# Causal mask of two query groups: added by VectorE on the scores in PSUM, in place of TensorE products

## The diff under test

For groups 0 and 1, TensorE no longer writes the mask (0 or -30000, through an identity product) into the 128 diagonal columns of each score tile ahead of the score product. The score product starts its own accumulation, VectorE then adds the mask in place on PSUM, and the exponential waits for that addition (semaphore `s_pmk`). The addition of step k stands last in VectorE's work at the head of the step's slot, behind a mask or a head's output due in the same slot and ahead of the slot's own results.

```diff
@@ the counts of steps
+            if g_ < 2 and prs[-1] >= 4 * g_:
+                k_pm += 1
...
+        PMK.append(k_pm)
@@ tensor_prog, scores(k)
-            if k == 0:
-                g.wait_ge(s_cst2, 112)
             where = [1024 if gq == 0 else ui * 1024 for ui in range(len(prs))]
-            if gq < 2:
-
-                for c0, pr in zip(where, prs):
-                    if pr >= 4 * gq:
-                        for e in range(2):
-                            c = c0 + e * 512 + 128 * (pr - 4 * gq)
-                            g.matmul(psc[:, c:c + 128], ident[:], mn[:, e, :], start=True, stop=False,
-                                     skip_group_check=True)
             for c0, pr in zip(where, prs):
                 off = 128 * max(0, pr - 4 * gq)
                 for e in range(2):
                     ins = g.matmul(psc[:, c0 + e * 512 + off:c0 + e * 512 + 512],
                                    kb[H % 2][e * 64:e * 64 + 64, pr * 128:(pr + 1) * 128],
                                    qb[H % 2][e * 64:e * 64 + 64, off:512],
-                                   start=(gq >= 2 or pr < 4 * gq), stop=True, skip_group_check=True)
+                                   start=True, stop=True, skip_group_check=True)
             ins.then_inc(s_sc, 1)
@@ vector_prog
+        def score_mask(k):
+            gq, h, prs = steps[k]
+            if gq >= 2 or not prs or prs[-1] < 4 * gq:
+                return
+            if k == 0:
+                g.wait_ge(s_cst2, 112)
+            g.wait_ge(s_sc, ORD[k])
+            for ui, pr in enumerate(prs):
+                c0, off = 1024 if gq == 0 else ui * 1024, 128 * (pr - 4 * gq)
+                v = psc[:, c0:c0 + 1024].rearrange("p (e q) -> p e q", e=2)[:, :, off:off + 128]
+                ins = g.tensor_tensor(v, v, mn[:], ALU.add)
+            ins.then_inc(s_pmk, 1)
@@ vector_prog, attention(s_)
             for H in EVAC_AT.get(s_, ()):
                 head_out(H)
+            if s_ in STEP_AT:
+                score_mask(STEP_AT[s_])
@@ scalar_prog, exponentials(k)
-            g.wait_ge(s_sc, ORD[k])
+            if gq < 2 and prs[-1] >= 4 * gq:
+                g.wait_ge(s_pmk, PMK[k])
+            else:
+                g.wait_ge(s_sc, ORD[k])
```

More of the change, by code:

```diff
@@ L1027, in _build_ternary @@
     s_msk = sem("msk")
+    s_pmk = sem("pmk")
     s_av = sem("av")
@@ L1128, in _build_ternary @@
         steps += [(g_, -1, ())] * 2
-    ORD, MSK, HEAD_END, k_sc, k_mk = [], [], {}, 0, 0
+    ORD, MSK, PMK, HEAD_END, k_sc, k_mk, k_pm = [], [], [], {}, 0, 0, 0
     for k, (g_, h, prs) in enumerate(steps):
```

## What the kernel has to compute

```python
x = x + attention(layernorm(x))
x = x + ffn(layernorm(x))

# attention, per head
scores = einsum('bhqd,bhkd->bhqk', q, k) / 8
scores = where(tril, scores, finfo.min)
out = einsum('bhqk,bhkd->bhqd', softmax(scores), v)

# ffn
h = silu(x @ w1.T * s1) * (x @ w2.T * s2)
h = gelu(h @ h1.T * sh1)
h = gelu(h @ h2.T * sh2)
return h @ w3.T * s3
```

## Where the time went without the edit

| | |
|---|---|
| time, median of 3 | 3006.1 us (2997.11 to 3290.33) |
| the profiled execution | 2997.35 us, span 2995.8 us |
| PE busy | 2882.7 us (96%) |
| DVE busy | 1177.4 us (39%) |
| ACT busy | 1218.5 us (41%) |
| chain that ended last | PE 89%, DVE 2%, ACT 1% |
| 170 to 450 us (group 0): PE idle | 19.7 us |
| the mask products (L1456) | 256, from 173.6 to 1006.3 us |

### One profiled run, no edit

The page is one execution under the profiler, slowest core; times in us unless marked ns, Lnnn a source line. Parts: engine busy times, 40 slices in busy tenths (PEclk is TensorE's granted clock), DMA queues, the critical chain, the costliest instruction groups (busy, mean ns, idle before and its releaser), DMA issues.

```text
span 2995.8 us, 68059 instructions; the slowest of 8 cores (2974.8 to 2995.8 us)
## 1 busy us (share of the span) xinstructions
PE 2882.7 (96%) x25121; PEld 2078.2 (69%) x25218; DVE 1177.4 (39%) x2949; ACT 1218.5 (41%) x1225; POOL 813.5 (27%) x628
## 2 busy tenths in 40 slices
PE   4889999999999999999999999999999999999999
PEld 2445554588788744788888644788888744888885
DVE  3645553422422255333333354333333355333334
ACT  2345623344444234455555245566666411111110
POOL 3898987788788400000000000000000000000000
PEclk8999999999999999999999999999999999999999
DMA  9778765588788853566656743555565452555555
GB/s 251 237 227 234 213 204 167 168 226 237 225 224 230 229 181 96 136 161 160 159 161 160 221 139 86 143 153 156 156 160 157 142 188 78 144 152 151 152 152 179
DMA packets 348560, 523.70 MB, mean 175 GB/s; under 512 B 30928, under 2 KB 164304, under 8 KB 347216
## 3 DMA queue, kind: packets, MB, share of 16 engines
q1 hardware_dynamic: 322896, 422.73, 51.6%
q0 software_dynamic: 20736, 75.51, 7.8%
q10 hardware_dynamic: 4608, 21.10, 2.0%
HBM read 443.59 MB, written 75.63 MB: 173 GB/s over the span
## 4 chain that ended last, share of the span: by engine, by line
PE 89%; SPq 3%; DMA 3%; DVE 2%; issue 2%; ACT 1%; ACTq 0%; DVEq 0%; another core or an unknown queue 0%
PE pf L1537 53%; PE pf L1556 14%; PE pf L1594 6%; PE psc L1461 5%; PE pav L1434 4%; PE pf L1521 4%; PE pf L1516 2%; SPq L1204 1%; DMA ring<-yc 1%; DMA k_sp<-kst 1%; PE pn L1493 0%; PE psc L1456 0%; PE pt L1483 0%; DMA qb<-q_sp 0%; DVE opnd L1800 0%
## 5 line engine op out<-in xcount | busy, mean ns | idle before, releaser
L1537 PE MATMUL pf<-opnd,ring 128*128 128x256 bf16 x14336 | 1606.4, 273 | 7.3 <-DVE opnd L1805 4.5
L1537 PEld LDWEIGHTS pf<-opnd,ring 128*128 128x128 fp8e4 x14336 | 1383.9, 98 | 248.8 <-issue 90.6
L1969 ACT ACTIVATE ptb<-psc,mb 128x2048 bf16<-128x2048 f32 x192 | 377.7, 1967 | 297.5 <-PE psc L1461 296.6
L1556 PE MATMUL pf<-xn_fm,ring 128*128 128x512 bf16 x1986 | 446.9, 379 | 9.3 <-issue 3.2
L1556 PEld LDWEIGHTS pf<-xn_fm,ring 128*128 128x128 fp8e4 x2048 | 194.8, 98 | 254.8 <-issue 29.1
L1974 ACT ACTIVATE ptb<-psc,mb 128x1024 bf16<-128x1024 f32 (+3 forms) x256 | 192.8, 791 | 220.9 <-PE psc L1461 213.2
L2083 ACT ACTIVATE opnd<-cc,c_sh 128x512 bf16<-128x512 f32 x128 | 92.4, 722 | 296.4 <-DVE cc L1877 295.3
L1594 PE MATMUL pf<-ring,opnd 128*128 128x512 fp8e4 x896 | 200.5, 383 | 8.3 <-DMA ring<-yc 8.2
L1434 PEld LDWEIGHTS pav<-vb,ptb 128*128 128x128 bf16 x4352 | 179.7, 98 | 41.0 <-issue 16.4
L1434 PE MATMUL pav<-vb,ptb 128*128 128x65 bf16 x4352 | 191.4, 194 | 11.0 <-DVE xs L1704 5.7
L2105 ACT ACTIVATE th<-pf,s1h 128x512 f32<-128x512 f32 x128 | 88.0, 687 | 270.3 <-PE pf L1556 268.5
(11 more groups left out here) (92 smaller groups left out, 2079.3 us busy)
## 6 DMA issues: line engine op xcount, KB each, us to landing
ring<-hc SPq DMA_DIRECT2D x512, 256.0 KB, 3.9
ring<-hq SPq DMA_DIRECT2D x384, 256.0 KB, 3.7
qin<-hq POOLq DMA_DIRECT2D x64, 512.0 KB, 6.9
hc<-qsum POOLq DMA_DIRECT2D x64, 512.0 KB, 5.2
ring<-w SPq DMA_DIRECT2D x128, 256.0 KB, 2.8
ring<-yc SPq DMA_DIRECT2D x64, 256.0 KB, 6.4
xbuf<-x_kv ACTq DMA_DIRECT2D x24, 512.0 KB, 8.9
ring<-yq SPq DMA_DIRECT2D x48, 256.0 KB, 3.6
```

The lines of the kernel that those rows point to most:

```text
L1537: ins = g.matmul(pf[n % 3][:, 0:256], ring[r % NS][:, k * 128:(k + 1) * 128], opnd[:, slot(m, k), :], start=(k == 0), stop=(k == 15))
L1556: ins = g.matmul(pf[n % 3][:], ring[r % NS][:, (j * 8 + ic) * 128:(j * 8 + ic + 1) * 128], xn_fm0[:, ic, :], start=(ic == 0), stop=(ic == 7))
L1969: g.activation(buf[:], psc[:], AF.Exp, scale=0.125, bias=bias).then_inc(s_exp, 1)
```

## Forecast, written ahead of the run

TensorE was taken to set the time: projections in group 0, FFN in group 1. Loss 20 us against gain 15 gave about +5 us on a kernel near 3001: 3006 us predicted, range 2984 to 3030.

## On the chip

Change in run time: +0.75%.

The changed kernel takes 3023.34 us (median of 10, lowest 3021.88); the ratio to the kernel before is 1.0075, 95% interval 1.0061 to 1.0089, so about 22 us longer. (Some executions of either kernel fell into a slower state; they are in the medians but not in the ratios, so the ratios are what is compared.)

The account below looks back on a forecast made before the run.

Parts of the forecast that it names:

- Which engine sets the time, and the gain: TensorE, projections in group 0, FFN in group 1: 256 mask products removed at 0.06 us save 15 us.
- No loss in group 1: Group 1's steps stand four slots apart, so the added latency was expected to cost nothing there.
- The duration of the addition: VectorE's 128 additions on 128x256 f32 of PSUM: 0.42 us each by the nearest row, 54 us in all.
- The loss in group 0: Chain of scores, addition, exponential, next scores through one score buffer; about 27 of 64 steps in neighbouring slots; loss 20 us.
- behind a square in a K or Q slot: Group 0: addition waits behind the previous slot's square; 18 K and Q neighbours x 0.8 us of TensorE wait, 14 us.
- behind a head's output: Group 0: 6 us more where a head's output stands ahead of the addition on VectorE.
- only neighbouring K and Q slots matter: Group 0: the loss was counted from 18 K and Q neighbours among about 27 of 64 steps in neighbouring slots.
- The rival: Three output banks and existing waits absorb later exponentials; only removed products count, about 2990 us; no chance of its own.

## Review

### Why the prediction was right in its direction and wrong in its size

**Main cause.** Group 0's additions were issued behind VectorE's other work, while the exponential, and through the single score tensor the next scores on TensorE, waited for them. TensorE's waits for the exponential in group 0 went from 3.8 to 32.6 us (mean of the cores). TensorE's clock fell with such waits, to 1.2 GHz for 27.2 us of group 0 instead of 4.4 us. With the same 128 additions, group 0's only issued earlier in VectorE's order, the waits were 8.2 us, the time at 1.2 GHz 7.0 us, and the kernel took 0.9983 of the time before, instead of 1.0075.

**Which engine sets the time, and the gain.** The prediction said that TensorE's products are the critical work and that 256 removed mask products at 0.06 us are worth 15 us. This held: leaving out group 0's mask altogether shortened its stretch by 5.4 us, and group 1, where the addition is harmless, became 8.2 us shorter; together 13.6 us, 0.053 us for each product. (Two executions with the same code of group 0 took 275.5 and 277.0 us in it, so the 5.4 us are good to about 1.5.)

**No loss in group 1.** Predicted because its steps stand about four slots apart. Right: with the change in group 1 alone the kernel took 0.996 of the time before (0.9935 to 0.9984).

**The duration of the addition.** Predicted 0.42 us from a neighbouring operation of the same shape; measured 0.407 to 0.433 us in group 0.

**The loss in group 0: the step that failed.** The prediction named the mechanism (scores, addition, exponential, next scores, with one score buffer), but sized the loss at 20 us: 14 for additions that stand behind a square in a K or Q slot, 6 for those behind a head's output. With group 0's mask left out altogether its stretch took 270.1 us, so the measured loss is 309.5 - 270.1 = 39.4 us. Three orders of the addition divide it. All figures are us, means of the eight cores; TensorE runs the same instructions in all four kernels.

| addition issued | group 0's stretch | adds | waits for the exponential | all of TensorE's idle time | its busy time | at 1.2 GHz |
|---|---|---|---|---|---|---|
| none (no mask) | 270.1 | | 4.1 | 18.0 | 249.8 | 5.0 |
| ahead of all VectorE work of the slot before | 277.8 | 7.7 | 8.2 | 24.3 | 251.7 | 7.0 |
| behind its square or value tile | 285.3 | 7.5 | 15.1 | 31.7 | 252.2 | 7.4 |
| behind its copies, maxima and statistics and a head's output too | 309.5 | 24.2 | 32.6 | 46.9 | 261.2 | 27.2 |

So the bare addition in the chain costs 7.7 us, the square or value tile ahead of it 7.5, and the rest of the queue 24.2. In the trace of the changed kernel, core 2, what stood between the scores and the late exponential divides the 35.0 us of waits against the prediction's terms:

| behind | predicted | waits | us |
|---|---|---|---|
| squares or a value tile alone | 14 | 9 | 7.1 |
| a head's output (and squares) | 6 | 9 | 7.8 |
| layernorm statistics (and squares) | nothing | 5 | 12.3 |
| a copy of transposes or a maximum | nothing | 2 | 1.4 |
| ScalarE's own work after the addition (transfers issued, table loads) | nothing | 5 | 6.4 |

The last line is mostly not new: such waits came to 3.9 us in the kernel before. On the other cores the statistics' share is 10.0 to 12.5 us. The term that was missing in VectorE's queue is thus the layernorm statistics of later blocks, 0.68 us each, issued in pairs: one addition stood behind two squares and four statistics and began 3.92 us after its scores. With them goes the premise that only neighbouring K and Q slots matter: there were 30 waits, more than the 27 neighbouring steps, and the longest, 3.63 us, stood at the turn from K to V slots. The trace of the kernel before had this in reach, among VectorE's groups, 170 to 450 us, core 6:

```profile
L1618 DVE BATCH_NORM_STATS2 stats<-xbuf 128x6 f32<-128x512 f32 x17 | 11.5, 676 | 0.0
L1617 DVE BATCH_NORM_STATS2 stats<-xbuf 128x6 f32<-128x512 f32 x16 | 10.9, 683 | 0.0
```

They count as busy time of an engine with room to spare, but they are also a queue ahead of something that TensorE will wait for.

**A term that was missing altogether.** TensorE's clock fell with long waits: after 3.49 us of waiting, eight V products took 3.60 us at a granted clock of 0.50 (the level of 1.2 GHz), where 1.90 is usual. Over group 0 the mean of a product, in ns (the last figure before the idle time), was in the kernel before, core 6, 200 to 425 us:

```profile
L1521 PE MATMUL pf<-xn_fm,wqk_bf 128*128 128x512 bf16 x299 | 71.8, 380 | 1.2 <-issue 0.8
L1516 PE MATMUL pf<-wv_bf,xn_fm 128*128 128x512 bf16 x248 | 58.7, 380 | 0.7 <-issue 0.6
```

and in the kernel after, core 2, 200 to 452 us:

```profile
L1515 PE MATMUL pf<-xn_fm,wqk_bf 128*128 128x512 bf16 x320 | 77.1, 386 | 0.0
L1510 PE MATMUL pf<-wv_bf,xn_fm 128*128 128x512 bf16 x256 | 63.6, 396 | 0.0
```

The size of the term is in the two outer lines of the table of orders: for the same instructions TensorE was busy 261.2 - 249.8 = 11.4 us longer, with 27.2 - 5.0 = 22.2 us more at half the clock; by an estimate, half of those 22.2 us, 11.1, is what the lower level costs. The other part of the loss is idle time, 46.9 - 18.0 = 28.9 us; the two come to 40.3, within 1 us of the 39.4. The Trainium skill, in "TensorE: Matmul & The Clock Gate", in the section on the clock gate, says that the default state is throttled and that activity releases the throttle; by that rule a wait of this kind is paid for twice, and the trace agrees: the clock fell within the wait, and the products behind it ran at 0.50.

**How much of the direction was luck.** The prediction set 20 us of loss against 15 of gain. The two kinds of wait that it priced measured 7.1 + 7.8 = 14.9 us in core 2's trace, about as much as the gain of 13.6. What made the kernel clearly slower are the statistics and the clock, which it had at nothing. That an addition in this chain can cost more than it gains was reasoned; that it does so here was in part luck.

**The rival.** The prediction's other side, that the three output banks and the waits already there absorb the later exponentials, would have given 2990 us. For the changed kernel it fell (with the additions issued first it came near, 2994.84 us): the output banks let the projections' evacuations lag, but nothing buffers the scores, which have one tensor.

### What to carry to other kernels

An operation moved to an idle-looking engine can cost, besides its own duration, whatever its new queue holds ahead of it; if the bottleneck engine waits for it through a single buffer, list everything that the receiving engine's program issues between the moment the input is ready and the operation, statistics and copies of other stages included. The place in the order is a free parameter: here it moved the same change from 0.75% slower to 0.17% faster. In group 1, where the steps stand about four slots apart, the same move was a gain without such care.

### What the runs showed of the hardware

- The added mask, a VectorE operation of 128x256 with one operand in PSUM and one in SBUF, took 0.407 to 0.433 us in every one of group 0's 64 steps (core 2), 49 of which overlapped a sum on GpSimd. An operation of the same shape with both operands in SBUF, put in its place in another run, took 0.398 to 6.869 us, median 1.435 (core 4): 0.398 to 0.426 in the 17 steps without such an overlap, median 2.42 in the 47 with one. The timeline of that run:

```profile
202.74 0.41 DVE L1694 TENSOR_TENSOR mkb<-bvbb,mkb 128x256 bf16<-128x256 f32 x1
...
205.74 2.02 POOL L1407 TENSOR_TENSOR qsum<-qin 128x1024 fp8e4<-128x1024 fp8e4 x1
...
206.77 3.23 DVE L1694 TENSOR_TENSOR mkb<-bvbb,mkb 128x256 bf16<-128x256 f32 x1
...
207.70 2.01 POOL L1409 TENSOR_TENSOR qsum<-qsum,qin 128x1024 fp8e4<-128x1024 fp8e4 x1
```

At 202.74 GpSimd was issuing transfers and the operation took 0.41 us; at 206.77 GpSimd was in its sums, and it took 3.23 us, to 210.00, just after the end of the second sum at 209.71. The Trainium skill, in "SBUF — State Buffer", section "Who interferes with whom", says that a VectorE instruction with at most one SBUF input, outside the two-port modes, does not contend with GpSimd; the additions agree, with one SBUF input and 0.42 us beside GpSimd's sums as without. The two operations differ in their output and arithmetic too, so no run here shows which of its operands made the slow one slow.

- A wait of TensorE can have an aftermath in its clock: busy for 0.44 of 3.60 us, TensorE ran the next 3.60 us at a granted clock of 0.50. Over group 0, 28.9 us more idle time went with 22.2 us more at 1.2 GHz.

- ScalarE issuing transfers is late with its arithmetic: four transfers held its queue for 3.99 us, and an exponential whose input was ready at 218.46 us started at 221.36.
